# Layer-norm statistics of two rows in one bn_stats instruction, in a two-layer graph kernel

**Profiler page.** The page is one execution under the profiler, slowest core; times in us unless marked ns, Lnnn a source line. Parts: engine busy times, 40 slices in busy tenths (PEclk is TensorE's granted clock), DMA queues, the critical chain, the costliest instruction groups (busy, mean ns, idle before and its releaser), DMA issues.

```text
span 970.2 us, 11352 instructions
## 1 busy us (share of the span) xinstructions
PE 681.9 (70%) x3092; PEld 444.5 (46%) x3092; DVE 807.0 (83%) x2191; ACT 613.2 (63%) x1396; POOL 586.1 (60%) x506
## 2 busy tenths in 40 slices
PE   3646656646664499999897888559999998678300
PEld 2425545534543355555464556536555554334200
DVE  4589998888899799988999998488979889999940
ACT  1569997979998766656666676456566553433540
POOL 4767777777770588887700000088888765666774
PEclk9658776877776599999999999569999999989755
DMA  8266757656653323232644376223231251132110
GB/s 224 84 203 200 203 178 226 186 156 202 199 159 124 124 96 101 67 124 73 225 127 139 98 211 176 69 91 101 66 127 44 71 180 42 44 122 88 48 44 28
DMA packets 87770, 123.01 MB, mean 127 GB/s; under 512 B 14188, under 2 KB 66854, under 8 KB 87707
## 3 DMA queue, kind: packets, MB, share of 16 engines
q1 hardware_dynamic: 69483, 99.36, 32.3%
q0 software_dynamic: 15680, 21.55, 7.9%
q10 hardware_dynamic: 2544, 1.38, 0.6%
HBM read 87.79 MB, written 45.05 MB: 137 GB/s over the span
## 4 chain that ended last, share of the span: by engine, by line
DVE 28%; POOL 24%; issue 17%; PE 15%; ACT 7%; DMA 6%; SPq 1%; POOLq 0%; DVEq 0%; ACTq 0%
POOL xs L461 17%; PE ps_y L714 6%; POOL xd L461 6%; DVE work L1295 5%; DVE ys L1121 5%; ACT stage L795 3%; DVE st L1102 2%; DVE ys L1268 2%; DVE opT L1295 2%; DVE st L1071 2%; POOL out L530 2%; DMA xs<-h_table,posI 2%; PE ps_t L680 1%; DVE st L1061 1%; DVE xd L1274 1%
## 5 line engine op out<-in xcount | busy, mean ns | idle before, releaser
L795 ACT ACTIVATE stage<-stage,nm,rs 128x128 f32<-128x128 f32 x800 | 319.6, 483 | 23.2 <-DVE nm L1056 21.6
L714 PE MATMUL ps_y<-work,wr 128*128 128x512 f32 (+1 forms) x528 | 228.0, 562 | 32.7 <-DVE work L1295 32.7
L461 POOL DMA_INDIRECT xs<-h_table,posI x98 | 136.3, 1391 | 176.1 <-DMA h_table<-ys 146.5
L461 POOL DMA_INDIRECT xs<-x_table,posI x98 | 130.4, 1331 | 63.1 <-DMA x_table<-xd 33.5
L714 PEld LDWEIGHTS ps_y<-work,wr 128*128 128x128 f32 x528 | 97.1, 195 | 127.7 <-issue 68.5
L1295 DVE SCALAR_TENSOR_TENSOR work<-typB,xs 128x896 f32<-128x896 uint8 x132 | 142.6, 1086 | 13.3 <-ACT xs L760 7.3
L530 POOL DMA_INDIRECT out<-xd,outI x98 | 108.4, 1106 | 56.5 <-issue 28.3
L461 POOL DMA_INDIRECT xs<-in_x,srcI x98 | 104.7, 1069 | 47.3 <-issue 28.3
L714 PE MATMUL ps_y<-opT,wr 128*128 128x512 f32 (+1 forms) x256 | 115.0, 574 | 16.8 <-DVE opT L1295 16.7
L461 POOL DMA_INDIRECT xd<-in_x,dstG x98 | 104.3, 1064 | 30.1 <-issue 29.6
L1061 DVE BATCH_NORM_STATS2 st<-stage 128x6 f32<-128x128 f32 x400 | 82.9, 278 | 21.0 <-DMA stage<-in_x 20.5
(11 more groups left out here) (206 smaller groups left out, 1115.5 us busy)
## 6 DMA issues: line engine op xcount, KB each, us to landing
stage<-in_x SPq DMA_DIRECT2D x39, 640.0 KB, 4.0
out<-stage SPq DMA_DIRECT2D x39, 640.0 KB, 3.1
xs<-alpha_rows SPq DMA_DIRECT2D x28, 448.0 KB, 5.3
x_table<-xd SPq DMA_DIRECT2D x14, 448.0 KB, 3.1
h_table<-ys SPq DMA_DIRECT2D x14, 448.0 KB, 3.5
work<-in_src SPq DMA_DIRECT2D x13, 448.0 KB, 5.3
ys<-in_edge_attr SPq DMA_DIRECT2D x6, 896.0 KB, 8.6
sameB<-same_rows SPq DMA_DIRECT2D x42, 112.0 KB
```

What stands on the lines that cost most here:

```text
L461: nc.gpsimd.indirect_dma_start(out=buf[:, t, :], out_offset=None, in_=table, in_offset=bass.IndirectOffsetOnAxis(ap=idx[:, t:t + 1], axis= ...
L714: mm = pe.matmul(ps_y[:, u, lo:hi], wr[:, r, :], rows, start=(r == 0), stop=(r == R - 1))
L795: ins = a.activation(slot(c)[:, r, :], slot(c)[:, r, :], ACT.Identity, bias=nm[:, h, n:n + 1], scale=rs[:, h, n:n + 1])
```

**Timings so far.**

| | before |
|---|---|
| time, three runs | 973.25 us median (969.68 to 974.24) |
| profiled execution, span | 970.2 us |
| VectorE (DVE) busy | 807.0 us, 83%, 2191 instructions |
| PE busy | 681.9 us, 70% |
| ScalarE (ACT) busy | 613.2 us, 63% |
| GpSimd (POOL) busy | 586.1 us, 60% |
| bn_stats of `stage`, first and second normalization | 400 at 278 ns and 400 at 279 ns |
| bn_stats of `xd` and `xs` | 196 at 279 ns and 98 at 278 ns |
| chain that ended last | DVE 28%, POOL 24%, issue 17%, PE 15%, ACT 7%, DMA 6% |

**Task.**

```python
def _layernorm(x, axis=-1, eps=1e-05):
    m = jnp.mean(x, axis=axis, keepdims=True)
    v = jnp.var(x, axis=axis, keepdims=True)
    return (x - m) / jnp.sqrt(v + eps)
...
    x = _layernorm(x + _L0_gnn_ref(x, edge_attr_128, src, dst, ...), axis=-1)
    x = _layernorm(x + _L1_gnn_ref(x, L1_gnn_W, ..., edge_index, edge_type_8), axis=-1)
```

**Patch.** bn_stats now reads two rows at once through a view in which the elements of the rows alternate: the even elements are one row, the odd ones the other. The six numbers are then count, mean and sum of squared deviations of each row by itself. `st` holds three numbers a row instead of six; `sums`, with its four operations, and the tile `sm` are gone; ScalarE's root reads `st` directly and writes the tile `sd`. Where a group has seven rows, three pairs are taken and the last row is read with each element twice, so that the group has an eighth place in `st` (GS = 8, W = 36 instead of 34).

```diff
-    W = 2 * BR + 2 * G
-    XD, XS = 2 * BR, 2 * BR + G
+    GS = G + G % 2
+    W = 2 * BR + 2 * GS
+    XD, XS = 2 * BR, 2 * BR + GS
...
-        st = sb("st", [P, 2, W, 6])
-        sm = sb("sm", [P, 2, W, 2])
-        df = sb("df", [P, 2, W])
+        st = sb("st", [P, 2, W, 3])
+        sd = sb("sd", [P, 2, W])
...
-                return a.activation(sd[:, h, lo:hi], df[:, h, lo:hi], ACT.Sqrt, bias=epsc[:, 0:1], scale=1.0 / D)
+                return a.activation(sd[:, h, lo:hi], st[:, h, lo:hi, 2], ACT.Sqrt, bias=epsc[:, 0:1], scale=1.0 / D)
...
-            def sums(k, lo, hi):
-                stats, s2, d = (a[:, k % 2, lo:hi] for a in (st, sm, df))
-                T.wait()
-                T.of(TT(s2, stats[:, :, 1:3], stats[:, :, 4:6], ALU.add))
-                T.step(TT(d, stats[:, :, 1], stats[:, :, 4], ALU.subtract))
-                T.step(STT(d, d, 32.0, d, ALU.mult, ALU.mult))
-                return TT(d, d, s2[:, :, 1], ALU.add)
-
             def scales(k, lo, hi):
-                dev, s2, r_, n_ = (a[:, k % 2, lo:hi] for a in (sd, sm, rs, nm))
+                dev, mean, r_, n_ = sd[:, k % 2, lo:hi], st[:, k % 2, lo:hi, 1], rs[:, k % 2, lo:hi], nm[:, k % 2, lo:hi]
                 T.step(v.reciprocal(r_, dev))
-                return STT(n_, s2[:, :, 0], -0.5, r_, ALU.mult, ALU.mult)
+                return STT(n_, mean, -1.0, r_, ALU.mult, ALU.mult)
+
+            def pair_stats(h, o, rows):
+                both = rows.rearrange("p a d -> p d a")
+                return v.bn_stats(st[:, h, o:o + 2, :].rearrange("p a c -> p (a c)"), both)
+
+            def single_stats(h, o, row):
+                twice = row.unsqueeze(2).to_broadcast([P, D, 2])
+                return v.bn_stats(st[:, h, o:o + 2, :].rearrange("p a c -> p (a c)"), twice)
...
-                for r in rows:
-                    T.of(v.bn_stats(st[:, k % 2, r, :], slot(k)[:, r, :]))
+                for r in pairs:
+                    T.of(pair_stats(k % 2, 2 * r, slot(k)[:, 2 * r:2 * r + 2, :]))
...
-            def bulk_sums(k, lo=0, hi=2 * BR):
-                sums(k, lo, hi).then_inc(b_sum, 1)
+            def bulk_sums():
+                T.wait()
+                dve.sem_inc(b_sum, 1)
...
-                    bulk_first(k, range((n - 1) * BR // 2, n * BR // 2))
+                    bulk_first(k, range((n - 1) * 3, min(n * 3, BR // 2)))
...
             def row_stats(buf, g, h, o):
-                for t in range(G):
-                    T.of(v.bn_stats(st[:, h, o + t, :], buf[:, g * G + t, :]))
+                for t in range(0, G - 1, 2):
+                    T.of(pair_stats(h, o + t, buf[:, g * G + t:g * G + t + 2, :]))
+                if G % 2:
+                    T.of(single_stats(h, o + G - 1, buf[:, g * G + G - 1, :]))
...
-                search(g, lambda n: bulk_shift(k) if n == 0 else bulk_second(k, range((n - 1) * 4, min(n * 4, BR))))
-                sums(k, 0, W).then_inc(b_sum, 1)
+                search(g, lambda n: bulk_shift(k) if n == 0 else bulk_second(k, range((n - 1) * 2, min(n * 2, BR // 2))))
+                bulk_sums()
```

More of the change, by code:

```diff
@@ L90, in graph_layers @@
     CARRIES = ("keys", "turn", "turn", "max", None, "sum", "whole", None)
-    W = 2 * BR + 2 * G
-    XD, XS = 2 * BR, 2 * BR + G
+    GS = G + G % 2
+    W = 2 * BR + 2 * GS
+    XD, XS = 2 * BR, 2 * BR + GS
+    assert BR % 2 == 0
     assert 0 < K_E[1] - K_M[1] < NG and SUMS[HA] > STORE[1] + 2
@@ L157, in graph_layers @@
         ident = identS[:, 1:P + 1]
-        sd = df
         m_node, m_edge = mixed[:, 0, :], mixed[:, 1, :]
@@ L1043, in _, with bulk_first @@
             dve.sem_inc(prol_d, 1)
-            def sums(k, lo, hi):
-                stats, s2, d = (a[:, k % 2, lo:hi] for a in (st, sm, df))
-                T.wait()
-                T.of(TT(s2, stats[:, :, 1:3], stats[:, :, 4:6], ALU.add))
-                T.step(TT(d, stats[:, :, 1], stats[:, :, 4], ALU.subtract))
-                T.step(STT(d, d, 32.0, d, ALU.mult, ALU.mult))
-                return TT(d, d, s2[:, :, 1], ALU.add)
             def scales(k, lo, hi):
-                dev, s2, r_, n_ = (a[:, k % 2, lo:hi] for a in (sd, sm, rs, nm))
+                dev, mean, r_, n_ = sd[:, k % 2, lo:hi], st[:, k % 2, lo:hi, 1], rs[:, k % 2, lo:hi], nm[:, k % 2, lo:hi]
                 T.step(v.reciprocal(r_, dev))
-                return STT(n_, s2[:, :, 0], -0.5, r_, ALU.mult, ALU.mult)
-            def bulk_first(k, rows=range(BR)):
+                return STT(n_, mean, -1.0, r_, ALU.mult, ALU.mult)
[5 more added lines that the diff above has]
+                return v.bn_stats(st[:, h, o:o + 2, :].rearrange("p a c -> p (a c)"), twice)
+            def bulk_first(k, pairs=range(BR // 2)):
                 dve.wait_ge(bulk_in[k % SLOTS], 16 * (k // SLOTS + 1))
-                for r in rows:
-                    T.of(v.bn_stats(st[:, k % 2, r, :], slot(k)[:, r, :]))
+                for r in pairs:
+                    T.of(pair_stats(k % 2, 2 * r, slot(k)[:, 2 * r:2 * r + 2, :]))
             def bulk_shift(k):
@@ L1065, in bulk_shift, with bulk_second @@
                 T.of(TT(slot(k - 1), slot(k - 1), mid(relu_row[:, 1, :], BR), ALU.add))
-            def bulk_second(k, rows=range(BR)):
-                for r in rows:
+            def bulk_second(k, pairs=range(BR // 2)):
+                for r in pairs:
                     if r == 0:
                         T.wait()
-                    T.of(v.bn_stats(st[:, k % 2, BR + r, :], slot(k - 1)[:, r, :]))
-            def bulk_sums(k, lo=0, hi=2 * BR):
-                sums(k, lo, hi).then_inc(b_sum, 1)
+                    T.of(pair_stats(k % 2, BR + 2 * r, slot(k - 1)[:, 2 * r:2 * r + 2, :]))
+            def bulk_sums():
+                T.wait()
+                dve.sem_inc(b_sum, 1)
             def bulk_scales(k, lo=0, hi=2 * BR):
@@ L1085, in bulk_step @@
                     bulk_second(k)
-                bulk_sums(k, 0 if first else BR, 2 * BR if second else BR)
+                bulk_sums()
                 bulk_scales(k, 0 if first else BR, 2 * BR if second else BR)
@@ L1095, in bulk_piece @@
                     bulk_second(k)
-                    bulk_sums(k)
+                    bulk_sums()
                 elif n == 6:
@@ L1276, in last_rows @@
                     row_stats(xd, g, g % 2, XD)
-                    sums(g, XD, XD + G).then_inc(f_sum, 1)
+                    T.wait()
+                    dve.sem_inc(f_sum, 1)
                 def last_scales(g):
```

**Outcome.** Change in run time: -1.5%.

The changed kernel takes 957.77 us (median of 4 runs, 956.0 to 963.17) against 973.75 us for the kernel before on the same chip: ratio 0.9851, 95% interval 0.9806 to 0.9897. Measured once more later it took 957.45 us against 972.46, ratio 0.9824 (0.9773 to 0.9876). It is 15 to 16 us faster; 986 us had been forecast, 13 us slower than before.

The account below looks back on a forecast made before the run. VectorE was taken as the fullest engine where the change acts (158.75 of 180 us): message groups +18 us, bulk steps +11, last stage -3, net +26, about half reaching the end: 986 us, range 944 to 998.

Parts of the forecast that it names:

- the price of the stride: VectorE statistics: alternating rows 512 B apart costs 0.69 ns an element, so a pair takes 0.50 us, 0.11 above two single rows.
- 26 us busier: VectorE net over the kernel: longer statistics in message groups and bulk steps outweigh the removed joins, +26 us.
- alternation free: Rival, VectorE statistics: alternating between two in-order rows costs nothing; VectorE loses about 65 us, 25 reach the end, 948 us; faster 0.38.
- the four joining operations: VectorE, message groups, bulk steps and last stage: removing the operations that join halves saves about 37 us.
- the fixed cost of bn_stats: VectorE statistics: about 0.06 us in each 0.194 us one-row pitch; without stride cost a pair takes 0.33 against 0.39.
- about half of VectorE's time counts: End of kernel: VectorE is not busy all the time, so about half of its net +26 us reaches the end, 986 us.

**Why the prediction was wrong.**

**The step that failed: the price of the stride.** The prediction took from a reduction over eight rows 512 B apart that reading with this stride costs 0.69 ns an element more, and charged it to a pair: 0.50 us instead of 0.33. The number holds for eight rows and was carried to a case that it does not cover. Measured in trains of eight, bn_stats over two rows in turn takes 2.72 us, over two rows side by side 2.69, over four rows in turn 4.02 and over eight 3.99. In the changed kernel five pairs take 1.75 us, 0.33 each. Reading the pairs side by side instead left the time at 957.87 us. So the forecast had VectorE 26 us busier, and it was 57.8 us less busy (749.3 instead of 807.0 us): the kernel got faster and not slower. The prediction had named this as its rival, alternation free, with about 65 us less and 948 us.

**What the kernel gained, and from what.** The changed kernel takes 957.8 us instead of 973.8. VectorE is relieved of the four joining operations (35 us of busy time, measured by leaving them out of the kernel before; the prediction had estimated 37) and of some of the fixed cost of bn_stats (1094 instructions of 0.194 us against 568 of 0.33, about 25 us). The trace has 57.8 us less in all, and 16 us of that reach the end. Both parts are needed: with the joins alone left out of the kernel before, the time was 972.3 us, with pairs but the joins put back 971.2 us, each as before within 0.3%.

**Where the rest went.** In the message stage nothing of it arrives: VectorE is busy 19 us less there, and the stage takes 246.0 us before and 245.9 after. GpSimd's gathers set its pace: its queue issues them back to back and waits for another engine for 2.6 of 244 us, and with half of them replaced by plain DMAs the first attention layer started 9.7 us sooner in the kernel before. A second limit lies close behind, since the same replacement in the changed kernel brought the layer no earlier than that (321.7 and 321.0 us). VectorE's free time turned into waiting for ScalarE's root, 29.3 us instead of 8.5. The gain comes from the attention layers and the last stage, 5.8 us in the first layer and 7.1 in what follows, where VectorE was busy 262 of 297 and 276 of 343 us, and from 3.0 us in the short stretches around the message stage. In line with this, putting the joins back outside the message stage alone took most of the gain away (970.4 us), and in the message stage alone 4 to 5 us (962.3 us), which is not clear of noise. PE was nearly as full as VectorE in the first layer, 258 of 297 us, and no run made its work lighter; what it keeps of the gain is not known.

**That about half of VectorE's time counts** was the prediction's other step. For a saving it was too much: 16 of 58 us. For more work it would have been too little: with the joins run twice, 34 us more of VectorE, the kernel took 1002.8 us, 30 more. The same kernel thus charges nearly nine tenths of added work and pays back a little over a quarter of what is removed, and nothing that can be measured of 25 us (pairs alone) or 35 us (joins alone).

**Why one half alone gives nothing** is shown in part. First, a gather of the message stage is held when it begins while VectorE runs one of three long instructions, and it then ends 0.75 to 0.84 us after that instruction. Leaving the joins out of the single-row kernel moved one of the three, the comparison that writes `work`, against the gathers: 36 instead of 25 of them took longer than 1.2 us, all gathers 215.9 us instead of 209.0, and the first layer began 1.7 us later or more than in the kernel before, not sooner, in each of the four traces of such kernels. With pairs and no joins there were 22 long ones, so this loss is missing there. Leaving the joins out only outside the message stage gave 0.5%, everywhere 0.0%. Second, in the layers PE can outrun the gathers: one wait of 3.0 us was followed by a lower granted clock and a group of 20.1 us instead of 17.1. With the gathers of the layers replaced by plain DMAs, each half showed a gain, 0.7% and 0.5%. What stays open is why both together still give 2.1% there, more than the sum of 1.3%, and why the pairs with the joins kept lose what they save: their first layer took 300.3 us, in an execution 4 us above their median, against 297.0 before and 291.2 with the whole change. The stages are known from one trace a kernel, and leaving the joins out in the message stage alone (977.5 against 975.3 us) is inside its uncertainty. The bend itself is measured, its mechanism only in these pieces.

**What to carry to other kernels.**

A price read from one access pattern holds for that pattern: the eight-row stride costs 0.64 ns an element, the two-row one nothing, so the forecast should have carried both prices. bn_stats over two interleaved rows gives two finished statistics for 0.33 us, the cost of one 256-element read, and needs no joins. Before counting what a busy engine saves, look stage by stage for the engine whose queue has no waits: work removed elsewhere brings nothing there. In this kernel more work was charged almost in full where less work was paid back in part. And taking instructions out of one engine shifts the rest against the other engines: look in the trace whether an engine that sets the pace is now held more often.

**What the runs showed of the hardware.**

- VectorE reads two float32 rows in turn, 512 or 2048 B apart, at the full rate (0.33 us for 256 elements in a train); four or eight rows in turn cost about 0.16 us more for 256 elements, and four cost as much as eight.
- An indirect gather of 128 rows takes GpSimd 0.94 us and 0.30 us to the next, but 25 of 196 took more than 1.2 us, up to 2.6, and in another kernel with the same gathers 36 did. All of these began while VectorE ran a float32 addition over 1280 elements, a scan over 896 or a comparison from int32 to bf16 over 896, and ended 0.75 to 0.84 us after it; beside bn_stats no gather took longer than 1.2 us. A plain DMA of as many rows from the same queue took 0.60 us in the mean.
- After PE had waited 3.0 us for a gather in an otherwise full stretch, its granted clock over the group was 0.92 (2.4 GHz with a part at 1.2) instead of 1.00, and its next four products took 2.96 us instead of 1.67.
